# Two PSUM banks each for the rotary matmuls of the projection stage

## The edit

`ps_ra` and `ps_rb` become two banks each, and an iteration uses the one with its parity. TensorE's wait is on VectorE's products of two iterations before, in place of one. To make room, `ps_lam`, a separate PSUM tile used once before the stage, becomes a view of the first two columns of `ps_ra`, and the first rotary matmul waits for its reader.

```diff
-                ps_ra = psp("ps_ra", [128, 512], F32)
-                ps_rb = psp("ps_rb", [128, 512], F32)
+                ps_ra = psp("ps_ra", [128, 2, 512], F32)
+                ps_rb = psp("ps_rb", [128, 2, 512], F32)
...
-                ps_lam = psp("ps_lam", [128, 2], F32)
+                ps_lam = ps_ra[:, 0, 0:2]
...
+                    rope_mul_hist = []
...
                                     em.wait("tensor", (sC.h, psem[it % 2]))
-                                    if rope_rel[0] is not None:
-                                        em.wait("tensor", (sV.h, rope_rel[0]))
-                                    em.add("tensor", lambda e, tn=tn, sl=sl:
-                                           e.matmul(ps_ra[:, 0:tn], paT_sb[:], qf[:, sl, 0:tn],
+                                    rp2 = it % 2
+                                    if it == 0:
+                                        em.wait("tensor", (sC.h, lexp))
+                                    if len(rope_mul_hist) >= 2:
+                                        em.wait("tensor", (sV.h, rope_mul_hist[-2]))
+                                    em.add("tensor", lambda e, tn=tn, sl=sl, rp2=rp2:
+                                           e.matmul(ps_ra[:, rp2, 0:tn], paT_sb[:], qf[:, sl, 0:tn],
                                                     start=True, stop=True))
...
                                     rope_rel[0] = sV.inc()
+                                    rope_mul_hist.append(rope_rel[0])
```

More of the change, by code:

```diff
@@ L533, in build_nc @@
                 em.wait("tensor", (sV.h, dred))
-                em.add("tensor", lambda e: e.matmul(ps_lam[:], ones1[:], dots[:, 128:130],
+                em.add("tensor", lambda e: e.matmul(ps_lam, ones1[:], dots[:, 128:130],
                                                     start=True, stop=True).then_inc(sT.h, 1))
@@ L537, in build_nc @@
                 em.wait("scalar", (sT.h, dbc))
-                em.add("scalar", lambda e: e.activation(lamt[:, 2:4], ps_lam[:], AF.Exp,
+                em.add("scalar", lambda e: e.activation(lamt[:, 2:4], ps_lam, AF.Exp,
                                                         bias=zbias[:], scale=1.0).then_inc(sC.h, 1))
@@ L707, in project @@
                                     em.wait("tensor", (sC.h, psem[it % 2]))
-                                    if rope_rel[0] is not None:
-                                        em.wait("tensor", (sV.h, rope_rel[0]))
-                                    em.add("tensor", lambda e, tn=tn, sl=sl:
-                                           e.matmul(ps_ra[:, 0:tn], paT_sb[:], qf[:, sl, 0:tn],
+                                    rp2 = it % 2
[5 more added lines that the diff above has]
+                                           e.matmul(ps_ra[:, rp2, 0:tn], paT_sb[:], qf[:, sl, 0:tn],
                                                     start=True, stop=True))
-                                    em.add("tensor", lambda e, tn=tn, sl=sl:
-                                           e.matmul(ps_rb[:, 0:tn], pbT_sb[:], qf[:, sl, 0:tn],
+                                    em.add("tensor", lambda e, tn=tn, sl=sl, rp2=rp2:
+                                           e.matmul(ps_rb[:, rp2, 0:tn], pbT_sb[:], qf[:, sl, 0:tn],
                                                     start=True, stop=True).then_inc(sT.h, 1))
                                     qf_rel[0] = sT.inc()
-                                    rp2 = it % 2
                                     em.wait("vector", (sT.h, qf_rel[0]))
@@ L721, in project @@
                                     em.add("vector", lambda e, tb=tb, tn=tn, rp2=rp2:
-                                           e.tensor_tensor(rt1[:, rp2, 0:tn], ps_ra[:, 0:tn],
+                                           e.tensor_tensor(rt1[:, rp2, 0:tn], ps_ra[:, rp2, 0:tn],
                                                            cos_sb[:, tb:tb + tn], ALU.mult))
                                     em.add("vector", lambda e, tb=tb, tn=tn, rp2=rp2:
-                                           e.tensor_tensor(rt2[:, rp2, 0:tn], ps_rb[:, 0:tn],
+                                           e.tensor_tensor(rt2[:, rp2, 0:tn], ps_rb[:, rp2, 0:tn],
                                                            sin_sb[:, tb:tb + tn], ALU.mult).then_inc(sV.h, 1))
                                     rope_rel[0] = sV.inc()
+                                    rope_mul_hist.append(rope_rel[0])
                                     em.wait("gpsimd", (sV.h, rope_rel[0]))
```

## The program it belongs to

```python
xn = _layernorm(x, axis=-1)                   # x: (2, 16384, 1024)
# attention layer, on xn
q1 = (xn @ Wq1) ; q2 = (xn @ Wq2)             # 1024 -> 1024, 16 heads of 64
k1 = (xn @ Wk1) ; k2 = (xn @ Wk2) ; v = (xn @ Wv)   # 1024 -> 128, 2 groups
q1, k1 = _rope(q1, k1, sin, cos)              # q_rot = [qe*cos - qo*sin, qe*sin + qo*cos]
q2, k2 = _rope(q2, k2, sin, cos)
lam = jnp.clip(jnp.exp(lq1 @ lk1) - jnp.exp(lq2 @ lk2) + 0.8, 0.1, 0.9)
# windows of 256 tokens, every 128 tokens
a = softmax(q1 k1^T / 8) v - lam * softmax(q2 k2^T / 8) v
a = a[:, :Lx]                                 # the windows overlap, so only half of x feeds them
s = a @ Wout + bout
# gated feed-forward layer, on xn too
g = silu((silu(xn @ wg.T) * (xn @ wu.T)) @ wd.T)
x = x + s * g
```

## The kernel as it stood

| What | Value |
|---|---|
| time, median of 3 runs | 2731.06 us (2728.46 to 2805.95) |
| profiled execution, its own time | 2727.78 us |
| its span, slowest core | 2726.4 us (cores 2707.8 to 2726.4) |
| TensorE matmuls, busy | 2173.1 us (80%) |
| ScalarE, busy | 1170.9 us (43%) |
| VectorE, busy | 969.0 us (36%) |
| mean granted TensorE clock, slowest core | 0.846 |
| projection stage, main matmuls from and to | 1499.0 to 1822.7 us |

### Its profile

One profiled execution on the slowest core, in us unless ns is written; L12 is line 12 of the kernel. 1 busy time (PEld: TensorE's weight loads), 2 busy tenths in 40 slices (PEclk: granted clock), 3 DMA queues, 4 the chain that ended last, 5 costly groups with the idle time before them and its releaser, 6 DMA issues.

```text
span 2726.4 us, 33991 instructions; the slowest of 8 cores (2707.8 to 2726.4 us)
## 1 busy us (share of the span) xinstructions
PE 2173.1 (80%) x9479; PEld 944.2 (35%) x9479; DVE 969.0 (36%) x2369; ACT 1170.9 (43%) x1937; POOL 208.7 (8%) x225
## 2 busy tenths in 40 slices
PE   3455998989899989899922666668889888888887
PEld 2232444444444434343411222223333333333332
DVE  2233212121212121201033333335665666566654
ACT  3354132222313131311144111137776777677764
POOL 1100000000000000000000223210001100110011
PEclk9999999999999999999955889986666666666666
DMA  8984424232424242424191000013111211121110
GB/s 159 163 143 131 147 93 132 101 129 98 140 95 149 94 141 99 141 83 137 64 206 41 1 0 1 1 55 78 54 47 47 75 66 47 47 71 69 47 47 31
DMA packets 74484, 236.53 MB, mean 87 GB/s; under 512 B 10434, under 2 KB 10435, under 8 KB 74052
## 3 DMA queue, kind: packets, MB, share of 16 engines
q1 hardware_dynamic: 50324, 172.52, 18.7%
q0 software_dynamic: 15024, 28.28, 7.3%
q10 hardware_dynamic: 8960, 33.56, 3.8%
HBM read 214.24 MB, written 46.14 MB: 96 GB/s over the span
## 4 chain that ended last, share of the span: by engine, by line
PE 28%; ACT 13%; issue 5%; DVE 4%; ACTq 1%; DVEq 0%; POOLq 0%
PE ps_p L674 5%; PE ps_w L972 5%; ACT pe_sb L859 4%; PE ps_a L884 4%; PE ps_w L963 3%; ACT rz_sb L894 3%; ACT rz_sb L899 3%; PE ps_r L923 2%; PE ps_s L849 2%; ACT qf L682 2%; PE ps_s L844 2%; PE ps_ra L711 1%; PE ps_a L879 1%; PE ps_vt L627 1%; ACT xa_tm L616 1%
## 5 line engine op out<-in xcount | busy, mean ns | idle before, releaser
L385 PE MATMUL ps_gu<-xn_fm,wgut 128*128 128x512 bf16 x1536 | 367.4, 382 | 79.3 <-DVE h_sb L406 37.9
L406 DVE TENSOR_TENSOR h_sb<-ps_gu,silu_g 128x512 bf16<-128x512 f32 x192 | 131.1, 691 | 559.3 <-ACT silu_g L401 559.3
L393 PE MATMUL ps_gu<-xn_fm,wgut 128*128 128x512 bf16 x1344 | 324.5, 382 | 0.0
L859 ACT ACTIVATE pe_sb<-ps_s,ubias 128x512 bf16<-128x512 f32 x512 | 319.7, 673 | 5.3 <-PE ps_s L844 2.1
L401 ACT ACTIVATE silu_g<-ps_gu,zbias 128x512 bf16<-128x512 f32 x192 | 130.0, 687 | 445.2 <-PE ps_xt L340 336.5
L884 PE MATMUL ps_a<-pe_sb,v_tm 128*65 128x256 bf16 (+1 forms) x768 | 184.8, 370 | 85.0 <-ACT rz_sb L899 80.8
L894 ACT ACTIVATE rz_sb<-ps_a,zbias 1x512 f32<-1x512 f32 x256 | 173.4, 677 | 179.4 <-PE ps_a L879 175.8
L385 PEld LDWEIGHTS ps_gu<-xn_fm,wgut 128*128 128x128 bf16 x1536 | 140.2, 98 | 256.8 <-issue 114.1
L907 DVE CAST asb_e<-ps_a 64x512 bf16<-64x512 f32 x256 | 175.9, 687 | 148.2 <-PE ps_a L879 144.5
L899 ACT ACTIVATE rz_sb<-rz_sb,zbias 1x512 bf16<-1x512 f32 x256 | 183.9, 718 | 25.2 <-ACT rz_sb L894 1.9
L393 PEld LDWEIGHTS ps_gu<-xn_fm,wgut 128*128 128x128 bf16 x1344 | 132.6, 99 | 162.0 <-issue 6.0
(11 more groups left out here) (122 smaller groups left out, 2471.8 us busy)
## 6 DMA issues: line engine op xcount, KB each, us to landing
wgut<-scr_gu SPq DMA_DIRECT2D x192, 512.0 KB, 3.4
xc<-x_ffn SPq DMA_DIRECT2D x32, 512.0 KB, 4.4
scr_g<-g_stage ACTq DMA_DIRECT2D x32, 512.0 KB, 2.6
g_tm<-scr_g ACTq DMA_DIRECT2D x16, 1024.0 KB, 6.6
x_win<-x_ffn SPq DMA_DIRECT2D x16, 1024.0 KB, 10.7
out<-o_stage SPq DMA_DIRECT2D x16, 1024.0 KB, 8.5
scr_gu<-stag SPq DMA_DIRECT2D x48, 256.0 KB, 4.9
xa_f<-x_attn SPq DMA_DIRECT2D x17, 512.0 KB, 5.1
```

The costliest lines, as they stand in the source:

```text
L385: e.matmul(ps_gu[par][:], wt[:, k, :], fm[:, k, :], start=(k == 0), stop=(k == 7)))
L393: e.matmul(ps_gu[2 + par][:], wt[:, 8 + k, :], fm[:, k, :], start=(k == 0), stop=last)))
L406: e.tensor_tensor(h_sb[:, m, :], ps_gu[2 + par][:], silu_g[par][:], ALU.mult).then_inc(sV.h, 1))
L859: e.activation(pe_sb[p][:, hp, :], ps_s[hp][p][:], AF.Exp, bias=ubias[:], scale=0.125).then_inc(sC.h, 1))
```

## A guess before measuring

The prediction took TensorE to bound the projection stage and subtracted about 5 us, for the shorter wait in 18 short tiles, from 2731.1 us, giving 2726 us with a range of 2715 to 2738 us.

## On the chip

New time over old: 0.9914, so faster.

The changed kernel is faster, by more than four times what was forecast, and its time lies outside the range: 2707.18 us (median of 10 runs) against 2728.71 us for the kernel before (10 runs beside it). The ratio is 0.9914, with a 95% interval of 0.9898 to 0.9931, so about 23 us are gained; this is still within 2%, the class that had the chance of 97%. Some executions of each of these kernels take up to about 5% longer, with a lower granted clock on the four cores of a die: the medians here count them in, the ratios leave them out. The profiled execution took 2701.97 us, with a span of 2700.6 us on its slowest core.

What follows compares the result with a forecast made beforehand.

Steps and rivals of the forecast that it cites:

- the class that had the chance of 97%: Whole kernel: a time within 2% of the kernel before; 2% went to faster by over 2%, 1% to slower.
- TensorE bounds the stage, and the old wait ends its idle time only in the 18 tiles of 128 tokens: Projection stage: the end waits for TensorE; VectorE releases it only in 18 short tiles, 21.0 us, ScalarE in 72, 79.6 us.
- The wait is worth 4.5 to 7 us: Short tiles' rotary matmul: starts 0.25 to 0.4 us earlier, eighteen times, 4.5 to 7 us gained.
- the two delays I allowed for: Short tiles: rotary matmul starts 0.25 us after ScalarE's copy ends, as in tiles of 512, or up to 0.4.
- The sum was that term and nothing else: Whole kernel: 2731.1 - 5 = 2726 us, a gain of 0.2%, with VectorE, GpSimd and the number of matmuls unchanged.
- The clock was named as a risk only for the attention stage: Attention stage: a slightly lower granted clock, 1% longer over roughly 900 us, adds 9 us, giving about 2735 us.

## Looking back

### Why the prediction was wrong

**The main cause.** The change gained about 23 us, a ratio of 0.9914, and a good 14 of them are TensorE's clock. In the kernel before, TensorE stood idle in each tile of 128 tokens for 1.17 us behind only eight short matmuls, and right behind that the granted clock fell from 2.4 to 1.2 GHz in 106 of 136 cases (17 short tiles on each of 8 cores; the last one ends the stretch from the first to the last rotary matmul); the next seven matmuls of 512 columns then took 3.13 us in place of 1.67. The looser wait, which the second bank makes possible, shortened that idle time to 0.77 us, and the falls went down to 34 of 136. With the banks kept and the old wait put back, the clock fell behind 86 of the 136 again. The number that shows what the clock is worth: with the old wait left in place and merely part of the idle time in the short tiles filled with matmuls nobody reads, the stretch became 19.8 us shorter and the kernel took 0.9923 of the time of the one before (0.9895 to 0.9951).

**TensorE bounds the stage, and the old wait ends its idle time only in the 18 tiles of 128 tokens: right.** After the change all 90 waits before a rotary matmul end with ScalarE's copy, and VectorE is gone from the list.

**The wait is worth 4.5 to 7 us: right, at its upper end.** The idle time before the rotary matmul of the short tile went from 1.17 to 0.77 us, 18 x 0.40 = 7.2 us. The matmul starts 0.25 us after ScalarE's copy ends, as in a tile of 512, which was the lower of the two delays I allowed for (up to 0.4). With the clock held full in both kernels, by three matmuls nobody reads in every rotary iteration, the stretch took 277.2 us with the old wait and 270.0 us with the looser one: 7.2 us, the same number in another way.

**The sum was that term and nothing else: this is the step that failed.** The prediction said that 2731.1 - 5 gives 2726 us, and that the next tile's work moves up "by the same amount". It took the duration of every matmul as fixed, and so put the clock of this stage at nothing, without a reason. The old kernel lost 21.5 us of the stretch to the clock (298.7 us against 277.2 us with the clock held full), the changed one 7.3 us, so 14.2 us came back. The range went down to 2715 us, but no term of the prediction stood behind that side of it. The profile before had the row for it: the granted clock of the stretch was 0.91, and the matmuls behind a short tile took 3.13 us. I read the timeline at one short tile that happened to have no fall behind it, and did not ask why the clock of the stage was under 1.

**The clock was named as a risk only for the attention stage, and only on the slower side: wrong in place and sign.** The attention part stayed at a granted clock of 0.65 in both kernels. The part behind the last rotary matmul went from 920.8 to 917.4 us on average; 1.4 us of that lie between it and the first score matmul, and are a fall of the clock again: before, it fell behind the last short tile on all eight cores, after on none (seven matmuls of 512 columns took 3.19 and then 1.67 us on core 3). The other 2 us are inside a spread over the cores of 3.7 us before and 6.6 us after in the attention part, and no run was made for them.

**What the Trainium skill says on it.** The page "TensorE: Matmul & The Clock Gate", section "What's actually happening", has the engine throttled by default, with recent activity releasing the throttle; the rows agree in so far as matmuls added in the short tiles kept the clock at 0.994. Its section "A second HAM failure mode: psum-queue depth-cycling" describes a kernel whose clock oscillates because TensorE idles a little and often between groups of matmuls. The trace agrees: 111 falls in the stretch before, and no single idle time of TensorE in it over 1.37 us.

**What stays open.** With the two banks kept and the old wait put back, the kernel took 2730.1 us against 2736.69 us, ratio 0.9979 (0.9966 to 0.9992), and 92 falls were counted in place of 111. Its waits are those of the kernel before to 0.1 us, and 19 falls at 1.46 us are 3.5 us per core, about the 3.4 us by which its stretch is shorter, so what the stretch shows of this small rest is clock too; whether the banks have to do with it was not told apart. Nor was it shown why a shorter idle time thins the falls out. They come in runs: on core 3 of the kernel before they stand behind eight short tiles in a row, 17.0 to 17.1 us apart, which is the time of one slice with a fall, then behind none of three, then behind six. The change also shortens the slice, and no run separates the shorter idle time from this changed rhythm.

### What to carry to other kernels

When idle time on TensorE is removed, ask twice what it is worth: once for the wait itself, and once for the matmuls behind it, by looking for groups of the same matmul with two durations and at what stood before the long ones. A stage whose mean granted clock is under 1 has a second term, which can be larger than the wait (14.2 us against 7.2 us here). A few matmuls whose result nobody reads, put where TensorE has little work between two idle times, measure it (ratio 0.9923 here), and as many put elsewhere (ratio 0.9993) are the control.

### What the runs showed of the hardware that was not expected

- The clock fell with no long pause: before the fall TensorE had been working, with an idle time of 1.09 us, then two matmuls of 512 and eight of 128 columns, then an idle time of 1.17 us. A shortening of the second by 0.40 us took the falls from 106 to 34 of 136 short tiles.
- The falls are not there behind every short tile: in the kernel before, core 3 had them behind the short tiles from 1517.96 to 1637.34 us and again from 1701.56 us on, and none between. The stretch from the first to the last rotary matmul differed by up to 11 us between cores (293.7 to 304.8 us) that do the same work with the same waits; with the clock held full it differed by 0.6 us (277.0 to 277.6 us).
- Work that nobody needs made the kernel faster: 270 added matmuls of 512 columns on each core, and 2704.93 us in place of 2736.69 us (ratio 0.9882, 0.9867 to 0.9897). Of these 31.8 us the stage explains 21.5.
